# The new tokens' share of the attention output as one fp32 product over 32 rows instead of a stack of three rounded parts over 96 rows

### What is the reference?

```python
x = x + lora_ffn(x)                                  # gated unit with an adapter for each of 32 sequences
q, k, v = x @ Wq.T, x @ Wk.T, x @ Wv.T               # 32 sequences of 32 new tokens, 32 query heads, 8 key heads
q, k = rope(rmsnorm(q)), rope(rmsnorm(k))
kc = k_cache[block_table]                            # 16 pages of 32 keys: 512 cached keys a sequence
vc = v_cache[block_table]
k_all, v_all = concat([kc, k]), concat([vc, v])      # 512 cached + 32 new keys
probs = softmax(where(valid, q @ k_all.T * scale, -1e30))
o = probs @ v_all                                    # the change acts on the new tokens' part of this sum
x = x + o @ Wo.T
```

### What does the change do?

The projection of v writes one fp32 copy to memory, instead of a rounded part and its rest; the subtraction on VectorE is left out. The attention loads the new values once (32 partitions instead of 3 times 32). The probabilities of the new tokens are scaled with the others in one instruction, turned into 32 rows instead of 96 and copied to fp32; the subtraction that made their rest is left out. The product is an fp32 one over 32 rows. The transposes now wait for ScalarE's copy of the unit before, where they waited for the subtraction.

```diff
-        vo = qvo[:, :, :].bitcast(F32R).rearrange("p i (l e) -> p i l e", l=2)
+        vo = qvo[:, :, 0:E]
...
-        nk_done, v_hi = sem("nk_done"), sem("v_hi")
+        nk_done, v_read = sem("nk_done"), sem("v_read")
...
                 def store_v(g, t):
-                    sp.wait_ge(pj_read, g * NT + t + 1)
-                    sp.dma_start(v_s[:, P * t:P * (t + 1), E * (g - GQK):E * (g - GQK + 1)].rearrange("l t e -> t l e"),
-                                 vo[:, t % 2, :, :].bitcast(F32))\
+                    sp.wait_ge(v_read, g * NT + t - GQK * NT + 1)
+                    sp.dma_start(v_s[P * t:P * (t + 1), E * (g - GQK):E * (g - GQK + 1)], vo[:, t % 2, :])\
...
-                            nc.scalar.activation(vo[:, t % 2, 0, :], pp[:, t % NP, :], ACT.Copy).then_inc(v_hi, 1)
+                            nc.scalar.activation(vo[:, t % 2, :], pp[:, t % NP, :], ACT.Copy).then_inc(v_read, 1)
...
-                        if kind == "v":
-                            dve.wait_ge(v_hi, s - GQK * NT + 1)
-                            nc.vector.tensor_tensor(vo[:, i, 1, :], pp[:, t % NP, :], vo[:, i, 0, :].bitcast(F32),
-                                                    ALU.subtract).then_inc(pj_read, 1)
-                        else:
+                        if kind != "v":
...
-                        ge(pe, pj_read, s - NP + 1)
+                        if isinstance(s, int) and s - NP >= NQK:
+                            pe.wait_ge(v_read, s - NP - NQK + 1)
+                        else:
+                            ge(pe, pj_read, s - NP + 1)
...
-        VN = 3 * S
...
-        vn = sb("vn", [P, 2, HH * HD], F32R)
+        vn = sb("vn", [S, 2, HH * HD])
...
-        pr = sb("pr", [P, 4, NKEY + VN])
+        pr = sb("pr", [P, 4, NKEY])
...
-        pTn = sb("pTn", [VN, 2, QR], F32R)
+        pTn = sb("pTn", [S, 2, QR])
...
-        ptn_hi, ptn_split = sem("ptn_hi"), sem("ptn_split")
...
                 def load_vn(b, i):
...
-                    for n, l in enumerate((0, 1, 0)):
-                        sp.dma_start(vn[S * n:S * (n + 1), i, :].bitcast(F32),
-                                     v_s[l, bass.ds(b * S, S), HH * HD * i:HH * HD * (i + 1)]).then_inc(vn_full[i], 16)
+                    sp.dma_start(vn[:, i, :], v_s[bass.ds(b * S, S), HH * HD * i:HH * HD * (i + 1)]).then_inc(vn_full[i], 16)
...
                 def store_o(b, i):
...
-                    nc.scalar.activation(pTn[:, i, :], pN[0:VN, 0:QR], ACT.Copy).then_inc(ptn_hi, 1)
+                    nc.scalar.activation(pTn[:, i, :], pN[0:S, 0:QR], ACT.Copy)
...
                 def copy_o(j, k):
...
-                    nc.vector.tensor_scalar(pr[:, k % 4, NKEY:NKEY + VN].rearrange("p (n s) -> p n s", s=S),
-                                            pr[:, k % 4, L:NKEY].unsqueeze(1).to_broadcast([P, VN // S, S]),
-                                            inv[:, i:i + 1], None, ALU.mult)
-                    nc.vector.tensor_scalar(pr[:, k % 4, 0:L], pr[:, k % 4, 0:L], inv[:, i:i + 1], None, ALU.mult)\
+                    nc.vector.tensor_scalar(pr[:, k % 4, :], pr[:, k % 4, :], inv[:, i:i + 1], None, ALU.mult)\
...
-                def split_t(j, k):
-                    u, i = NU * j + k, k % 2
-                    dve.wait_ge(ptn_hi, u + 1)
-                    low = slice(VN - S, VN)
-                    nc.vector.tensor_tensor(pTn[low, i, :], pN[low, 0:QR], pTn[low, i, :].bitcast(F32), ALU.subtract)\
-                        .then_inc(ptn_split, 1)
...
                 def body(j, odd, more):
...
-                        back(split_t, j, k, COPY)
...
                 def turn(j, k):
...
-                    ge(pe, ptn_split, u)
+                    ge(pe, pt_done, u)
...
-                    nc.tensor.transpose(pN[0:VN, 0:QR], pr[:, k % 4, NKEY:NKEY + VN], ident[:, :]).then_inc(t_done, 1)
+                    nc.tensor.transpose(pN[0:S, 0:QR], pr[:, k % 4, L:NKEY], ident[:, :]).then_inc(t_done, 1)
...
                 def values(j, k):
...
-                        pe.wait_ge(vn_full[h // HH], VN // S * 16 * (BT * j + m + 1))
+                        pe.wait_ge(vn_full[h // HH], 16 * (BT * j + m + 1))
...
-                    pe.wait_ge(ptn_split, u + 1)
...
-                    nc.tensor.matmul(out, vn[0:VN, h // HH, hd], pTn[:, i, :], start=False, stop=True).then_inc(pv_done, 1)
+                    nc.tensor.matmul(out, vn[:, h // HH, hd], pTn[:, i, :], start=False, stop=True).then_inc(pv_done, 1)
...
                 def body(j, odd, more):
...
-            v_s=nc.dram_tensor("v_s", (2, T, HK * HD), F32).ap(),
+            v_s=nc.dram_tensor("v_s", (T, HK * HD), F32).ap(),
```

### What does the profiler show before the change?

The page is one execution under the profiler, slowest core; times in us unless marked ns, Lnnn a source line. Parts: engine busy times, 40 slices in busy tenths (PEclk is TensorE's granted clock), DMA queues, the critical chain, the costliest instruction groups (busy, mean ns, idle before and its releaser), DMA issues. The chain is left out here.

```text
span 1675.3 us, 29872 instructions
## 1 busy us (share of the span) xinstructions
PE 1575.6 (94%) x8798; PEld 1303.2 (78%) x8798; DVE 943.0 (56%) x2432; ACT 768.7 (46%) x2409; POOL 353.9 (21%) x413
## 2 busy tenths in 40 slices
PE   7799999898999999999799999999989999989999
PEld 6677776444777777888688898889879889878887
DVE  4211111512888888882576777677767767733334
ACT  2222110102655555663465666566656656633322
POOL 1100000000666655650211121112111111100000
PEclk9899999998999999999899999999999999989999
DMA  4300020102454546467888889788888888753331
GB/s 160 80 24 24 24 80 1 42 19 82 145 169 142 165 144 205 134 195 259 262 283 277 268 277 288 246 288 286 280 247 281 287 292 271 245 178 101 101 101 50
DMA packets 243557, 293.31 MB, mean 175 GB/s; under 512 B 29048, under 2 KB 184856, under 8 KB 243288
## 3 DMA queue, kind: packets, MB, share of 16 engines
q1 hardware_dynamic: 224296, 223.44, 42.8%
q0 software_dynamic: 18432, 67.12, 11.8%
q10 hardware_dynamic: 688, 1.07, 0.2%
HBM read 232.82 MB, written 58.72 MB: 174 GB/s over the span
## 5 line engine op out<-in xcount | busy, mean ns | idle before, releaser
L1320 PE MATMUL pS<-kg,qb 128*128 128x288 f32 (+1 forms) x1024 | 287.6, 404 | 27.1 <-DMA qb<-q_s 14.8
L1231 ACT ACTIVATE pr<-pr,nmax 128x544 f32<-128x544 f32 x256 | 192.0, 750 | 231.7 <-DVE nmax L1277 231.7
L1343 PEld LDWEIGHTS pO<-pT,vg 128*128 128x128 f32 x2048 | 270.8, 194 | 27.2 <-DMA vn<-v_s 14.2
L1343 PE MATMUL pO<-pT,vg 128*128 128x128 f32 x2048 | 274.7, 278 | 8.8 <-DMA vn<-v_s 8.7
L1277 DVE CUSTOM_DVE_ANT_0 pr<-pS,mask 128x544 f32<-128x544 f32 x256 | 185.6, 725 | 101.1 <-PE pS L1320 94.3
L1320 PEld LDWEIGHTS pS<-kg,qb 128*128 128x128 f32 x1024 | 178.2, 194 | 63.0 <-issue 19.0
L1045 PE MATMUL pp<-wTh_q,xh 128*128 (+1 forms) x384 | 160.9, 419 | 22.4 <-DVE kg L938 12.8
L976 POOL TENSOR_TENSOR kg<-kg,woT 128x256 f32<-128x256 f32 x160 | 151.4, 968 | 139.0 <-DVE kg L938 139.0
L1329 PE MATMUL pP<-ident,pr 128*128 128x128 f32 x1024 | 161.4, 281 | 0.0
L1047 PE MATMUL pp<-wTh_q,xl 128*128 (+1 forms) x384 | 151.3, 394 | 0.0
L1046 PE MATMUL pp<-wTl_q,xh 128*128 (+1 forms) x384 | 151.0, 393 | 0.0
(11 more groups left out here) (171 smaller groups left out, 2780.2 us busy)
## 6 DMA issues: line engine op xcount, KB each, us to landing
kg<-kc_s SPq DMA_DIRECT2D x512, 128.0 KB, 3.3
q_s<-qvo SPq DMA_DIRECT2D x64, 256.0 KB, 2.3
qb<-q_s SPq DMA_DIRECT2D x64, 256.0 KB, 6.3
o_s<-oo SPq DMA_DIRECT2D x32, 512.0 KB, 8.6
o_in<-o_s SPq DMA_DIRECT2D x16, 1024.0 KB, 6.8
vn<-v_s SPq DMA_DIRECT2D x192, 64.0 KB, 4.4
kn<-in_L_cond_k_cache_dram SPq DMA_DIRECT2D x16, 512.0 KB, 4.3
kc_s<-ko SPq DMA_DIRECT2D x16, 512.0 KB, 3.5
```

Source lines behind the costliest of these rows:

```text
L1231: nc.scalar.activation(pr[:, k % 4, 0:NKEY], pr[:, k % 4, 0:NKEY], ACT.Exp, bias=nmax[:, i:i + 1], scale=-1.0, accum_out=total[:, i:i + 1] ...
L1320: mm = nc.tensor.matmul(pS_keys[:, keys], qb[h // HH][:, h % HH, :], kg[m % 2][:, first_page:end_page, h, :], start=True, stop=True)
L1343: nc.tensor.matmul(out, vg[m % 2][:, c, HD * h:HD * (h + 1)], pT[:, i, P * c:P * (c + 1)], start=(c == 0), stop=False)
```

### What were the times without the change?

| what | before |
|---|---|
| time, median of 3 runs | 1675.43 us (1674.02 to 1676.36) |
| the profiled execution | time 1677.33 us, span 1675.3 us |
| granted TensorE clock, mean | 0.979 |
| TensorE busy | 1575.6 us (94%) |
| VectorE busy | 943.0 us (56%) |
| ScalarE busy | 768.7 us (46%) |
| memory traffic | 293.31 MB, 175 GB/s |
| 780 to 830 us (end of the projection, start of the attention): TensorE busy, DMA share | 39.22 us of 50, 0.82 |
| 830 to 1460 us (attention): TensorE busy, DMA share | 604.95 us of 630, 0.86 |
| 1460 to 1490 us (end of the attention): TensorE busy, DMA share | 21.76 us of 30, 0.40 |
| 1490 to 1675 us (output projection): TensorE busy, DMA share | 182.12 us of 185, 0.32 |

### What did the forecast say?

The prediction took TensorE to bound the attention, and summed 16 us for the fp32 product, less 6 for waits and 1 for the v projection, to about 9 us more: 1684.5 us, range 1675 to 1695 us.

### Faster or slower?

The edit cost 5.2% of the run time.

The changed kernel takes 1762.2 us (1761.79 to 1763.14) beside 1674.72 us for the kernel before: a ratio of 1.0525, with an interval of 1.0507 to 1.0543. It is 87.5 us slower. The profiled executions have spans of 1761.2 and 1675.3 us, 85.9 us apart.

A forecast was written before the change was run, and what follows sets the result against it.

The forecast's parts named there:

- The step that failed: New tokens' product on TensorE: 32 rows stream in the same time as 128, so each unit grows by about 0.06 us.
- The price of the type: New tokens' product: rounded 0.14 us, fp32 about 0.20 us; about 0.06 us a unit, about 16 us over 256 units.
- The waits: TensorE's attention waits, 8.7 us for new values and 6.5 us for queries, shrink with fewer loads and longer units: 6 us back.
- TensorE bounds the attention: Attention, 830 to 1460 us: TensorE was busy for 604.95 of 630 us and runs steady units without a gap.
- VectorE's lost work: Attention: the scaling and subtraction VectorE loses lie off the path and should give nothing in the steady units.
- the transpose into 32 rows: Attention on TensorE: it still streams 128 columns and should stay as it is.
- the shorter v projection: The v projection loses a subtraction and half of its stores, counted as less than 1 us.
- The way to the other side: Rounded product's 0.14 us hides a type-change stall, waits go nearly altogether: near 1662 us; faster by over 0.2% had chance 0.18.

### Why was the prediction wrong?

The change makes the new tokens' product in fp32 over 32 rows, between products and transposes over 128 rows. The measured outcome was 87.5 us slower, where 9 us slower had been forecast.

**The main cause.** TensorE stalls when its row count goes from 128 to 32 and back, once in each of 256 units. With the changed kernel's product padded to 128 rows with zeros, and nothing else changed but those zeros, a steady unit fell from 2.92 to 2.58 us and the kernel from 1762.2 to 1683.0 us (the kernel before took 1672.6 us on that chip). With the old rounded product cut to 32 rows, in the kernel before, the unit rose from 2.445 to 2.76 us and the kernel from 1672.6 to 1723.8 us. So the change of rows costs 0.32 to 0.34 us a unit with either type: 87 us here. A second 32-row product beside the first added only 0.21 us a unit, so not each product pays it, the change does; and 64 rows paid the same (1760.7 us). In the trace of the changed kernel the weight loads on either side of the change start together with their matmuls, while those around them start 0.11 us or more ahead; in the padded kernel these two start 0.11 us ahead as well.

The Trainium skill, page "TensorEngine Tiling (Array Packing)", section Key Properties, says: "Changing tiling mode (not just tile) drains the TensorE". Its section When to Use Tiling names row tiling for contractions of up to 64 rows. The traces fit both: 32 and 64 rows stall, by 0.32 to 0.34 us there and back, 96 and 128 do not. That the row count of a plain product set such a mode here, and that the stall is this drain, no trace shows.

**The step that failed.** "I take it that 32 rows are streamed in the same time as 128, since the columns set the number of steps." For the streaming that is so, as the second 32-row product shows. But the step priced the product alone and not the change from its neighbours' rows to its own and back. That term, 87 us as measured, stood in the sum at nothing.

**The price of the type was mis-sized.** The prediction took 0.20 - 0.14 = 0.06 us a unit from the distances of starts; with the product padded to 128 rows, the unit grew by 0.135 us, 34 us in all instead of 16. The rounded product's recorded start seems to lie early: the four fp32 products ahead of it take 0.89 us in the padded kernel, not 0.81. So the rounded product is worth 0.06 us by the starts, or 0.085 us by the whole unit, not 0.14, and the fp32 one 0.22, not 0.20. A distance between starts of unlike instructions was read as a duration. The 34 us hold also what the step from 96 rows to 128 and the narrower transposes do.

**The waits were mis-sized the other way.** Counted were 6 us back of the 15 us in which TensorE idled for new values and queries. In fact the units longer than a steady one, worth 41 us in the kernel before, fell to 8 us. Idle time missed that a wait can cost twice itself: in the kernel before, a wait of 1.91 us for queries made a unit 3.9 us longer, because the granted clock fell to 0.50 behind it and the next eight products took 2.07 us instead of 1.05. A longer unit is enough to hide most of them: with the rounded product cut to 32 rows, all loads and subtractions kept, they fell to about 10 us. The two loads that the change saves are worth 3.0 us, measured with the product at 128 rows. How far the lighter VectorE and the smaller stores of v helped was not separated.

**What held.** TensorE bounds the attention; VectorE's lost work, 137 us, gave nothing that shows in the steady units; the transpose into 32 rows costs no more than into 96. For the shorter v projection under 1 us was counted, and no run shows that it gave anything: the attention started 2.1 us earlier, but 1.8 us earlier too in the run that kept the old projection and only cut the rounded product to 32 rows. The way to the other side, a rounded product that hid a stall at the change of type, was the reverse of what happened: the rounded one was cheaper than it looked, and the 32-row one in its place brought the stall.

**The sum as measured,** in us of the span: type 34, change of rows 87, long units -33, earlier start of the attention -2, together 86.

### What carries over to other kernels?

Before making a product smaller on TensorE, look at the rows of what stands before and behind it: a contraction of 32 or 64 rows between ones of 128 cost 0.3 us here, more than the product itself, and zero rows up to 128 took it away. If small contractions can't be padded, put several of them one right behind the other, so that the change is paid once. And take durations on TensorE from the period of a whole unit, not from distances between starts of unlike instructions; likewise, take the worth of waits from the mean unit against the steady one, since idle time leaves out a slow clock behind it.

### What did the runs show of the hardware?

- A wait of TensorE of 1.91 us cost 3.9 us, since the granted clock fell to 0.50 behind it (1374.6 to 1376.3 us of the kernel before); one of 1.18 us at a granted clock of 1.00 cost 1.4 us.
- The stall doesn't care for the type, and hardly for the number of instructions: 0.315 us with one fp32r instruction, 0.34 us with two fp32 ones.
- A change of the column count had no such price: the transpose with 32 stationary columns, between others with 128, takes 0.11 us from its start to the next (1105.36 to 1105.47 in the padded kernel), as the one with 96 did.
- An fp32r product of 128 columns over 96 rows adds 0.06 to 0.09 us to the sequence, an fp32 one over 128 rows 0.22 us, as the kernel before and the padded kernel show side by side.
